# A recommendation tower on one core: small-table lookup by halves in the first layer's idle PSUM bank, transposes and top layers in a bank each, an operand no longer copied to PSUM

**Trace summary.** The page is one execution under the profiler, slowest core; times in us unless marked ns, Lnnn a source line. Parts: engine busy times, 40 slices in busy tenths (PEclk is TensorE's granted clock), DMA queues, the critical chain, the costliest instruction groups (busy, mean ns, idle before and its releaser), DMA issues.

```text
span 979.0 us, 15464 instructions
## 1 busy us (share of the span) xinstructions
PE 757.5 (77%) x5856; PEld 614.0 (63%) x5856; DVE 566.8 (58%) x548; ACT 419.2 (43%) x561; POOL 532.5 (54%) x500
## 2 busy tenths in 40 slices
PE   1131257288888989897999988897989888899997
PEld 1121145276766767675868776775868676778886
DVE  5451067165557558584756755675658555687920
ACT  0030036125444455454355624445354445575731
POOL 7777714746566577666456755656475646500000
PEclk9995568689998999997979988897999889999998
DMA  5775125466465647566553757375665846366500
GB/s 140 180 152 113 18 58 126 82 117 129 109 116 112 127 91 154 111 137 127 130 117 83 141 140 126 88 142 105 143 117 100 146 108 120 89 132 160 128 1 1
DMA packets 228552, 110.53 MB, mean 113 GB/s; under 512 B 176923, under 2 KB 186259, under 8 KB 228269
## 3 DMA queue, kind: packets, MB, share of 16 engines
q1 hardware_dynamic: 211854, 101.83, 43.0%
q0 software_dynamic: 15872, 4.09, 9.5%
q10 hardware_dynamic: 752, 3.62, 1.0%
HBM read 96.19 MB, written 13.28 MB: 112 GB/s over the span
## 4 chain that ended last, share of the span: by engine, by line
PE 69%; issue 15%; another core or an unknown queue 6%; ACT 4%; POOL 3%; DVE 1%; DMA 1%; ACTq 0%; SPq 0%; DVEq 0%
PE pt L303 15%; PE ph L291 10%; PE ph L292 9%; PE ph L293 9%; PE pq L282 7%; PE ph L297 6%; POOL rows L252 3%; PE pq L263 3%; PE pt L319 3%; PE pt L270 3%; PE pt L314 2%; PE pt L312 1%; ACT g_sb L396 1%; ACT pairs_hi L396 1%
## 5 line engine op out<-in xcount | busy, mean ns | idle before, releaser
L252 POOL DMA_INDIRECT rows<-tbl,idx x496 | 532.3, 1073 | 318.0 <-PE ph L293 126.2
L591 DVE TENSOR_TENSOR pairs_lo<-raws,pairs_hi 117x1024 fp32r<-117x1024 f32 x192 | 233.6, 1218 | 106.0 <-ACT pairs_hi L396 53.1
L396 ACT ACTIVATE pairs_hi<-raws 117x1024 fp32r<-117x1024 f32 x192 | 196.5, 1051 | 94.3 <-DVE raws L584 51.9
L291 PE MATMUL ph<-pairs_hi,w_hi 117*128 117x512 f32 x384 | 197.2, 514 | 51.1 <-issue 43.4
L584 DVE TENSOR_TENSOR raws<-pa,sh 117x1024 f32<-117x1024 f32 x128 | 156.3, 1222 | 88.2 <-issue 36.8
L303 PE MATMUL pt<-g_sb,w 128*128 128x128 f32 x1248 | 153.0, 283 | 27.8 <-issue 25.8
L303 PEld LDWEIGHTS pt<-g_sb,w 128*128 128x128 f32 x1248 | 150.0, 199 | 33.1 <-issue 32.1
L292 PE MATMUL ph<-pairs_hi,w_lo 117*128 117x512 f32 x384 | 161.3, 420 | 5.4 <-issue 5.4
L293 PE MATMUL ph<-pairs_lo,w_hi 117*128 117x512 f32 x384 | 161.1, 420 | 5.3 <-issue 5.2
L291 PEld LDWEIGHTS ph<-pairs_hi,w_hi 117*128 117x128 f32 x384 | 78.3, 204 | 92.6 <-issue 69.7
L396 ACT ACTIVATE g_sb<-pq 128x1280 f32<-128x1280 f32 x64 | 79.3, 1238 | 126.7 <-remote 102.2
(11 more groups left out here) (47 smaller groups left out, 493.2 us busy)
## 6 DMA issues: line engine op xcount, KB each, us to landing
sh<-shifted SPq DMA_DIRECT2D x320, 234.0 KB
rows<-tbl,idx POOLq DMA_INDIRECT x496
shifted<-rows SPq DMA_DIRECT2D x64, 80.0 KB
fieldwise<-turned SPq DMA_DIRECT2D x16, 312.0 KB
xd<-fieldwise SPq DMA_DIRECT2D x128, 39.0 KB
blk<-blocks SPq DMA_DIRECT2D x16, 250.0 KB
w<-w1t ACTq DMA_DIRECT2D x1, 2496.0 KB
wt_sb<-wt ACTq DMA_DIRECT2D x2, 512.0 KB
```

Of the source, the lines that this page charges most:

```text
L252: pool.indirect_dma_start(rows[:, p, f, :], None, tables[f][:, :], bass.IndirectOffsetOnAxis(ap=idx[:, t, f:f + 1], axis=0)).then_inc(done ...
L291: nc.tensor.matmul(o, w0_hi[:, n, :], hi, start=start, stop=False)
L396: return nc.scalar.activation(o, i, ACT.Copy)
L591: nc.vector.tensor_tensor(pairs_lo[:, k % 2, n0:n1, :], raws[:, n0:n1, :], pairs_hi[:, k % 2, n0:n1, :].bitcast(f32), ALU.subtract).then_i ...
```

**Starting point.**

| | before |
|---|---|
| median of 3 runs | 984.73 us (966.81 to 985.47) |
| profiled execution | 980.81 us, span 979.0 us |
| TensorE matmul busy | 757.5 us (77%), 5856 instructions |
| VectorE busy | 566.8 us (58%) |
| ScalarE busy | 419.2 us (43%) |
| GpSimd busy | 532.5 us (54%) |
| chain that ended last, by engine | PE 69%, issue 15%, unknown queue 6%, ACT 4%, POOL 3% |
| mean granted TensorE clock | 0.895 of full |

**Computes.**

```python
e = jnp.stack([tbl_0[ids[:, 0]], ..., tbl_38[ids[:, 38]]], axis=1)     # (2048, 39, 16)
x0 = h = e
for W in (W0, W1):                                   # 128 outputs each
    h = jnp.einsum('bfd,bqd,hfq->bhd', x0, h, W.reshape(128, 39, h.shape[1]))
    outs.append(h)
z = jnp.sum(jnp.concatenate(outs, axis=1), axis=2)   # (2048, 256)
h = jnp.concatenate([z, dense_ctx], axis=1)          # + 16 dense values
h = jnp.maximum(h @ W_top1 + b_top1, 0.0)            # 512
h = jnp.maximum(h @ W_top2 + b_top2, 0.0)            # 256
return h @ W_top3                                    # (2048, 1)
```

**Patch.** Three things change. First, the lookup of the small tables writes the `ph` bank that the first layer is not using in that slot: its first half in the tile's second slot, its second half in the third, where both halves were in the second slot; the masking of the second half moves to the next chunk on VectorE. Second, the bank `pa`, until now a copy in PSUM of the first shifted operand, becomes `pc`, which the second layer and the top layers write, so `pt` is left to the transposes; the wait for `s_ga` moves from the middle of the slot to just before the contraction, the wait for the top layers' reads moves behind `main`. Third, the copies into `pa` go, VectorE reads the first operand from SBUF like the others, and the load that refills its buffer waits for the products and no longer for the copy.

```diff
-USES = tuple(max(...) + 1 for n in range(1, NL))
+USES = tuple(max(...) + 1 for n in range(NL))
...
-        pa = pb("pa", [P, NPA, NB])
+        pc = pb("pc", [P, NB])
...
-        QC = (1, 3)
+        first = (pq[:, 1, :], pq[:, 3, :])
...
-                if k >= 2 and n == 0:
-                    sp.wait_ge(s_a, k - 1)
-                if k >= 2 and n:
-                    sp.wait_ge(s_pairs, PAIR_OPS * (k - 2) + USES[n - 1])
+                if k >= 2:
+                    sp.wait_ge(s_pairs, PAIR_OPS * (k - 2) + USES[n])
...
# TensorE, slot(k); cin2 and mlp now write pc instead of pt
                 if k >= 2:
                     pe.wait_ge(s_h, k - 1)
+                if cc in (2, 3) and t + 2 < TILES:
+                    pe.wait_ge(s_sel, 2 * (t + 2) + cc - 1)
                 main(k, 0)
                 main(k, 1)
                 main(k, 2)
                 if k:
-                    top_read(k - 1)
                     transpose_h(k - 1)
-                if k >= 2:
-                    pe.wait_ge(s_ga, k - 1)
                 if cc == 1 and t + 2 < TILES:
-                    candidates(t + 2, 0, QC[0])
-                    candidates(t + 2, 1, QC[1])
+                    candidates(t + 2, 0, ph[:, (k + 1) % 2, :])
+                if cc == 2 and t + 2 < TILES:
+                    candidates(t + 2, 1, ph[:, (k + 1) % 2, :])
                 main(k, 3)
                 main(k, 4)
                 main(k, 5)
                 main(k, 6)
                 if k:
-                    pe.wait_ge(s_hT, k)
+                    top_read(k - 1)
                 if cc == 0 and t >= 2:
                     mlp(t - 2, 2)
                 if cc == 1 and t:
...
                 if k:
-                    if cc == 1 and t + 2 < TILES:
-                        pe.wait_ge(s_sel, 2 * (t + 2) + 2)
+                    if k >= 2:
+                        pe.wait_ge(s_ga, k - 1)
                     contract(k - 1)
...
# ScalarE
-            def copy_a(k):
...
-                copy(pa[0:R, k % NPA, :], sh[:, k % 2, 0, :]).then_inc(s_a, 1)
...
# VectorE, pair(k, e) and chunk(k)
-                x = (sh[:, k % 2, v, :] if v else pa[0:R, k % NPA, :]).unsqueeze(1).to_broadcast([R, len(loads), NB])
+                x = sh[:, k % 2, v, :].unsqueeze(1).to_broadcast([R, len(loads), NB])
...
                 if cc == 2 and t + 2 < TILES:
-                    masked(t + 2, 0, QC[0])
+                    masked(t + 2, 0, ph[:, 0, :])
                     picked(t + 2, 0)
                 pair(k, 2)
                 low(k, 0)
-                if cc == 2 and t + 2 < TILES:
-                    masked(t + 2, 1, QC[1])
+                if cc == 3 and t + 2 < TILES:
+                    masked(t + 2, 1, ph[:, 1, :])
                     picked(t + 2, 1)
```

More of the change, by code:

```diff
@@ L26 @@
 PAIR_OPS = len(GROUPS)
-USES = tuple(max(e for e in range(PAIR_OPS) if any(n in ab for ab in GROUPS[e])) + 1 for n in range(1, NL))
+USES = tuple(max(e for e in range(PAIR_OPS) if any(n in ab for ab in GROUPS[e])) + 1 for n in range(NL))
 SROWS = F + max(max(b, b + q * (SH - 1)) for b, q in LOADS)
@@ L36 @@
 ROUND_OF = (0, 0, 1, 1, 2, 2)
-NPA = 1
 M1, M2 = 4, 2
@@ L133, in build @@
         s_sh = [[sem(f"s_sh{b}_{n}") for n in range(NL)] for b in range(2)]
-        s_a = sem("s_a")
         s_pairs, s_main = sem("s_pairs"), sem("s_main")
@@ L262, in candidates @@
                     for a in range(PARTS):
-                        last = nc.tensor.matmul(pq[:, q, o * P:(o + 1) * P], oneh[:, n * P:(n + 1) * P], tabs[:, n, a, :],
+                        last = nc.tensor.matmul(q[:, o * P:(o + 1) * P], oneh[:, n * P:(n + 1) * P], tabs[:, n, a, :],
                                                 start=a == 0, stop=a == PARTS - 1)
@@ L302, in cin2 @@
                 for f in range(F):
-                    last = nc.tensor.matmul(pt[:, 0:P], w1[:, f, :], g_sb[:, f, :], start=f == 0, stop=f == F - 1)
+                    last = nc.tensor.matmul(pc[:, 0:P], w1[:, f, :], g_sb[:, f, :], start=f == 0, stop=f == F - 1)
                 last.then_inc(s_z2, 1)
@@ L310, in mlp @@
                     for m in range(M1):
-                        o, w = pt[:, m * P:(m + 1) * P], slice(m * P, (m + 1) * P)
+                        o, w = pc[:, m * P:(m + 1) * P], slice(m * P, (m + 1) * P)
                         nc.tensor.matmul(o, wt1_sb[:, 0, w], z[:, 0, :], start=True, stop=False)
@@ L318, in mlp @@
                         for a in range(M1):
-                            last = nc.tensor.matmul(pt[:, e * P:(e + 1) * P], wt2_sb[:, a, e * P:(e + 1) * P],
+                            last = nc.tensor.matmul(pc[:, e * P:(e + 1) * P], wt2_sb[:, a, e * P:(e + 1) * P],
                                                     u1[:, a, :], start=a == 0, stop=a == M1 - 1)
@@ L323, in mlp @@
                     for a in range(M2):
-                        last = nc.tensor.matmul(pt[0:1, 0:P], wt3_sb[:, a:a + 1], u2[:, a, :],
+                        last = nc.tensor.matmul(pc[0:1, 0:P], wt3_sb[:, a:a + 1], u2[:, a, :],
                                                 start=a == 0, stop=a == M2 - 1)
@@ L373, in _ @@
                         pe.wait_ge(s_sel, half + 1)
-                    candidates(t, half, QC[half])
+                    candidates(t, half, first[half])
             pe.wait_ge(s_sel, 4)
@@ L382, in _ @@
             k, t = CHUNKS - 1, TILES - 1
-            top_read(k)
             transpose_h(k)
@@ L386, in _ @@
             contract(k)
+            top_read(k)
             mlp(t - 1, 2)
@@ L449, in copy_z2 @@
                 act.wait_ge(s_z2, t + 1)
-                copy(z[:, 1, :], pt[:, 0:P]).then_inc(s_z2c, 1)
+                copy(z[:, 1, :], pc[:, 0:P]).then_inc(s_z2c, 1)
             def mlp_out(t, part):
@@ L454, in mlp_out @@
                 if part == 0:
-                    last = nc.scalar.activation(u1.rearrange("p m b -> p (m b)"), pt[:, :], ACT.Relu)
+                    last = nc.scalar.activation(u1.rearrange("p m b -> p (m b)"), pc[:, :], ACT.Relu)
                 elif part == 1:
                     for e in range(M2):
-                        last = nc.scalar.activation(u2[:, e, :], pt[:, e * P:(e + 1) * P], ACT.Relu,
+                        last = nc.scalar.activation(u2[:, e, :], pc[:, e * P:(e + 1) * P], ACT.Relu,
                                                     bias=b2_sb[:, e:e + 1])
@@ L462, in mlp_out @@
                         act.wait_ge(s_out[t % 2], 16 * (t // 2))
-                    last = copy(y[:, t % 2, :], pt[0:1, 0:P])
+                    last = copy(y[:, t % 2, :], pc[0:1, 0:P])
                 last.then_inc(s_act, 1)
@@ L479, in slot @@
                 t, cc = k // BPT, k % BPT
-                late = k in (BPT - 2, BPT - 1)
                 if k:
@@ L492, in slot @@
                     copy_hT(k - 1)
-                    copy_a(BPT)
-                    copy_a(BPT + 1)
                 if cc != 2:
@@ L498, in slot @@
                     copy_hT(k - 1)
-                if not late:
-                    copy_a(k + 2)
                 if cc == 1 and t and t + 1 < TILES:
@@ L514, in _ @@
             turn(0)
-            copy_a(0)
             high(0, 0)
-            copy_a(1)
             high(0, 1)
@@ L553, in masked @@
                 mask = inblk[:, t, OG * half:OG * half + OG, :]
-                nc.vector.tensor_tensor(sel[:, :, :, :], pq[:, q, :].rearrange("p (f r d) -> p f r d", f=OG, r=NR),
+                nc.vector.tensor_tensor(sel[:, :, :, :], q[:, :].rearrange("p (f r d) -> p f r d", f=OG, r=NR),
                                         mask.unsqueeze(3).to_broadcast([P, OG, NR, D]), ALU.mult).then_inc(s_sel, 1)
@@ L567, in pair @@
                 v, loads = GROUPS[e][0][0], [b for _, b in GROUPS[e]]
-                if v == 0:
-                    dve.wait_ge(s_a, k + 1)
-                for n in loads if v == 0 else [v] + loads:
+                for n in [v] + loads:
                     dve.wait_ge(s_sh[k % 2][n], 16 * (k // 2) + 16)
@@ L642, in _ @@
             for half in range(2):
-                masked(0, half, QC[half])
+                masked(0, half, first[half])
                 picked(0, half)
@@ L653, in _ @@
             for half in range(2):
-                masked(1, half, QC[half])
+                masked(1, half, first[half])
                 picked(1, half)
```

**Outcome.** New time over old: 0.977, so faster.

The changed kernel takes 950.66 us (median of 10 runs, 942.64 to 970.02), the kernel before 985.94 us (10 runs). The ratio of their undisturbed runs is 0.977, with a 95% interval of 0.971 to 0.982; disturbed runs, the profiled one after among them, are left out of it, so it is not the quotient of the medians. So the gain is some 23 us by the ratio (2.3%) and 35 us by the medians. The profiled execution after took 960.22 us, 20.6 us less than the one before (980.81 us).

What follows compares the result with a forecast made beforehand. TensorE was taken to bound the kernel once the first tiles' gathers are in; 25.7 us of waits plus 10 us of clock minus 4 us gave 32 us, from 984.7 to about 953 us, range 928 to 982 us.

Steps and rivals of the forecast that it cites:

- likeliest outcome: Whole kernel: faster by over 2%, chance 0.63, against 0.27 for within 2% and 0.10 for slower by over 2%.
- The size of the wait: TensorE's waits for ScalarE's copy of the contraction: 22.7 us ahead of the lookup plus 3.0 us elsewhere, 25.7 us gained.
- The clock term: TensorE's granted clock, 0.72 then 0.85 around one wait: 1.7 us of lost work, six times that counted as 10 us.
- The price: Next slots begin only behind a mask, and VectorE masks just ahead of first-layer work: 4 us taken off.
- The copies into PSUM: ScalarE loses 38.3 us of copies, but is 43% busy and 4% of the chain: counted as nothing.
- The unexplained gaps: TensorE's short "issue" gaps within the contraction, 21.0 us: unrelated to the banks, so they stay.
- The rival: VectorE's mask wait, now twice a tile, reaches TensorE through low parts: adds 65 us, near 1014 us; slower: chance 0.10.

**Why the prediction was right, and which of its terms were not.**

**The cause.** The small tables' lookup wrote two of the four PSUM banks that the contraction uses, so in the tile's second slot TensorE stood until ScalarE had copied the last contraction out: from 200 to 930 us it stood idle for 30.3 us ahead of the lookup before, and for 0.7 us after. The change gives the lookup another bank, so that this wait can move behind four more first-layer products, and this move is the gain. With the lookup and its wait moved and nothing else changed, the kernel took 962.46 us where the kernel before took 992.6 us (ratio 0.962, interval 0.954 to 0.970). With the whole change, but the wait put back in mid-slot, it took 986.99 us (0.993), although the lookup kept its new bank. The whole change measured 950.66 us against 985.94 us, ratio 0.977. The prediction was 953 us by this mechanism; that the number came so near is in part luck, as the terms below show. Its likeliest outcome, faster by over 2%, is not decided: the interval, 0.971 to 0.982, reaches to both sides of it.

**The size of the wait: too small.** The prediction summed 22.7 + 3.0 = 25.7 us of waits for ScalarE's copy from one profile, by the rows that name the copy. In the same places of the same profile 7.6 and 9.9 us more named nobody; with the wait moved in the three slots without a lookup, 12.9 us ahead of the next product (9.9 unnamed, 3.0 named) became 0.6 us. So the wait was up to 43.2 us. In three other kernels that keep it in mid-slot, the rows that name the copy came to 44.1 us (the wait put back), 49.3 us (only the copies into PSUM out) and 50.9 us (only the lookup put back). All three lack the copies into PSUM and ran where the kernel before took 992.6 us, so whether the 25.7 us were a low sample was not separated.

**Where it cost.** Of these waits, those ahead of the lookup are the ones that count. When the wait was moved to the contraction in the other three slots and left in the lookup's slot, the time did not change (979.41 against 977.48 us, ratio 1.000): the waits in those slots left the list, while the gaps inside the contraction grew from 21.0 to 28.9 us. The prediction had the contraction meet the wait in the new order. In the lookup's slot it is the second layer, some 9 us long and ahead of the contraction, that needs the same copy first; it comes four first-layer products later than the old place of the wait. That this distance is the reason was not tried by itself.

**The clock term: not seen in the profiles, and not settled.** The prediction added 10 us because the granted clock stood at 0.72 and 0.85 in two windows of 4 us around one such wait. By its own rows that was too much: in the first window TensorE was busy for 1.83 of 4.00 us, and idle time had been counted with the wait already, so the lost work is 0.28 x 1.83 + 0.15 x 4.00 = 1.1 us and not 1.7. Between the two profiles the clock hardly rose (0.93, 0.91 and 0.90 before, 0.93, 0.91 and 0.91 after, from 200 to 800 us). In the kernel before it also fell beside gaps of a kind that the change leaves in place; these windows lie behind two gaps of 1.05 and 1.08 us within a contraction (the clock is the third figure from the end):

```profile
488.00:492.00 4.00, 2.92 (x16) 2.44 (x16) 0.00 (x1) 2.42 (x3) 0.01 (x1) 0.64 0.61 194
492.00:496.00 4.00, 4.00 (x13) 2.89 (x11) 1.83 (x2) 1.19 (x3) 3.05 (x4) 0.51 0.10 30
```

A dip beside one wait is not shown to be that wait's doing until it goes with the wait. But the profile after is not a good witness: its mean clock, 0.897, is the lowest of the twelve executions of the changed kernel (the others 0.899 to 0.918). With the lookup alone moved, the executions that count in the ratio had 0.912 in the mean (three of them), the kernel before beside them 0.897 (fourteen). So some clock came back there. In the one profile of that kernel it was 0.936 from chunk 9 to chunk 49, against 0.915 before, and TensorE was busy for 468.6 us instead of 472.3 us: 3.7 us for this stretch. What the clock is worth in the whole change no run shows.

**The price: 4 us taken off, 9.3 us found.** The prediction took off 4 us because slots would begin only behind a mask and VectorE would mask just ahead of work for the first layer. In the changed kernel's profile no row of TensorE names the mask; 4.3 us of waits for the low parts fit the second reason, and 5.0 us for the copied transposes were not foreseen. Nor were 19.1 us more of gaps in the second layer. So 32 us were forecast from a wait that was too small, a clock term that the profiles do not show and a price that left out most of what came back; their sum lies between 23 us (by the ratio) and 35 us (between the medians) because the errors cancelled. In the two profiles, from 200 to 930 us, the gaps ahead of the lookup and of the next product fell by 42.5 us, from 43.2 to 0.7 us; in sum 22.7 us came back in other places, which leaves 19.8 us.

**What was said to stay or to count for nothing.** The copies into PSUM were counted as nothing, and rightly: without them, nothing else changed, the kernel took 992.94 against 992.6 us. The unexplained gaps were said to stay; in sum they nearly did (54.8 and 51.4 us), but those of the second layer grew from 7.2 to 26.3 us while those ahead of the lookup and of the next product went. Part of the removed wait is thus seen again elsewhere.

**The rival.** The prediction's way to end slower was VectorE's wait at the mask, now twice a tile, reaching TensorE through the low parts. Its first half came true: VectorE's idle time at the mask rose from 162.4 to 205.5 us. Its second half did not: TensorE's wait for low parts was 4.3 us from 200 to 930 us. In the changed kernel VectorE finishes a low part 4.4 to 7.0 us before TensorE takes it (medians of the three parts of a chunk, chunks 9 to 55; a slot takes some 11.4 us), which leaves room for most such waits. The rival's price of 9 us a tile was also too high: 50.8 of its 131.0 us were one wait near the start, at 132 us, and the waits at the mask after 250 us took 1.7 to 8.7 us each.

**What made the copy late.** In one lookup slot of the kernel before, the timeline of TensorE and ScalarE shows it:

```profile
455.17 1.13 PE L282 MATMUL pq<-xd,hT 32*128 32x80 f32 x32
...
460.88 1.24 ACT L396 ACTIVATE g_sb<-pq 128x1280 f32<-128x1280 f32 x1 [5.33 <-remote]
...
462.17 2.74 PE L263 MATMUL pq<-tabs,oneh 125*128 125x128 bf16 x24 [3.15 <-ACT g_sb L396]
```

The contraction's last matmul is over at 456.30 us by the (modelled) record; ScalarE, idle for 5.33 us, starts its copy at 460.88, and TensorE, which has waited 3.15 us, goes on at 462.17. So ScalarE was not busy with something else: word of the contraction came 4.6 us late. By the semaphore's records it came over 0.5 us late in 27 of the 64 chunks before (0.8 to 6.5 us) and in 29 after (0.7 to 6.6 us). In 16 of the 26 chunks before in which it came over 1 us late, one to three later updates of TensorE's semaphores followed within 0.2 us, and in none of the punctual ones; so it looks as if the updates were held up and not the products. With 27 of each later tile's 31 gathers left out it came late in none, TensorE has no gap from 200 to 600 us, its granted clock is 1.00 there, and the kernel takes 779.38 us. The wait that the change removed is thus one outlet of a larger loss that the gathers bring; most of that loss remains: a tile between chunks 9 and 49 takes 53.9 us before, 52.2 us after and 41.5 us with few gathers. By which path a gather holds TensorE up stays open: the run took away GpSimd's issuing and the gathers' traffic at once.

**What to carry to other kernels.**

When two users share PSUM banks, look at what the second one's wait forces to stand still; giving the smaller user a bank that is idle in that slot lets the wait move behind work that was to be done anyway. Size a wait by its place in the program, with the rows that name nobody, and by more than one profile where it comes in some tiles only; expect part of it to come back elsewhere. Do not add the clock's recovery to it without a run in which the wait is absent, and read the clock there from several executions. Before polishing waits one by one, take away the suspected common source once, even at the price of part of the computation: here it took 124.6 us from the stretch between chunks 9 and 49, where the change took 17.6 us.

**What was not expected of the hardware.**

Indirect gathers, which TensorE has no part in, cost it nearly a quarter of its time in the middle of the kernel: a tile took 41.5 us with few of them against 53.9 us, with 200.00 us busy of 200 us at a clock of 1.00 against about 175 us at 0.91 to 0.93. (The whole kernel took 779.38 us against 977.48 us; some 66 us of this lie before chunk 9, in the kernel's start, which was not looked into.) Of the 124.6 us between chunks 9 and 49, 67.0 us were idle time of TensorE and 57.6 us longer busy time for the same products. All other loads stayed, and the DMA rate was higher (151 to 155 GB/s against 120 to 124 GB/s), so the total rate of transfers is not what disturbs it. After the last gather the kernel before runs the same way, from 850 to 950 us:

```profile
850.00:950.00 100.00, 100.00 (x857) 84.16 (x856) 73.34 (x68) 59.59 (x80) 0.69 (x1) 1.00 0.48 113
```
